# Residual rows to GpSimd, weights' arithmetic spread out, loops unrolled, and down weights read in place

**Profiler page.** How to read it: one execution, slowest core, us unless ns; L and a number is a source line. 1 busy time by engine, 2 the same in 40 slices (tenths; PEclk the granted TensorE clock), 3 DMA queues, 4 the chain that set the end, 5 groups by cost and what they waited for, 6 DMA issues and landing times.

```text
span 329.8 us, 5850 instructions
## 1 busy us (share of the span) xinstructions
PE 269.6 (82%) x1447; PEld 196.0 (59%) x1448; DVE 249.8 (76%) x696; ACT 196.6 (60%) x568; POOL 226.6 (69%) x328
## 2 busy tenths in 40 slices
PE   7999689949865089998998891469699999999883
PEld 5344244435633066556676570458699999999663
DVE  4653969999999999999999598878645556654215
ACT  1467769682443424665565499856366667777324
POOL 2535549999999999999996295477427777754400
PEclk9999799999959569997979876599989999999998
DMA  7442434411000150010114550311101111111084
GB/s 187 89 140 83 130 116 123 143 52 45 0 1 0 44 131 19 18 31 1 34 34 94 140 245 25 104 48 50 40 11 57 48 56 49 48 50 34 33 256 129
DMA packets 34539, 24.20 MB, mean 73 GB/s; under 512 B 12688, under 2 KB 32144, under 8 KB 34384
## 3 DMA queue, kind: packets, MB, share of 16 engines
q1 hardware_dynamic: 31296, 19.43, 20.4%
q0 software_dynamic: 2144, 4.46, 4.4%
q10 hardware_dynamic: 1072, 0.01, 0.2%
HBM read 15.24 MB, written 8.65 MB: 72 GB/s over the span
## 4 chain that ended last, share of the span: by engine, by line
DVE 34%; PE 29%; issue 6%; ACT 6%; DMA 3%; DVEq 1%; POOL 0%; POOLq 0%; ACTq 0%; SPq 0%
PE banks L1717 16%; DVE banks L1272 8%; DVE banks L1254 7%; PE banks L1727 7%; DVE outer L1263 4%; DVE ring L1240 4%; PE banks L1772 2%; PE banks L1673 2%; ACT qs L766 2%; DVE banks L1218 2%; DVE ring L1213 1%; ACT xn L757 1%; DVE ring L1184 1%; DMA gateT<-expert_rows 1%; DVE banks L1190 1%
## 5 line engine op out<-in xcount | busy, mean ns | idle before, releaser
L1645 PE MATMUL banks<-slots_buf,ident 128*128 128x256 f32 (+3 forms) x236 | 58.8, 397 | 16.0 <-POOL slots_buf L119 15.7
L1717 PE MATMUL banks<-slots_buf,states 128*128 (+2 forms) x468 | 60.5, 280 | 3.1 <-DVE slots_buf L1441 1.4
L1645 PEld LDWEIGHTS banks<-slots_buf,ident 128*128 128x128 f32 x236 | 40.1, 206 | 35.2 <-issue 14.9
L1717 PEld LDWEIGHTS banks<-slots_buf,states 128*128 128x128 f32 (+1 forms) x468 | 54.9, 185 | 5.4 <-issue 4.3
L1447 DVE TENSOR_TENSOR slots_buf<-slots_buf,banks 128x384 f32<-128x384 f32 x39 | 21.6, 554 | 34.5 <-ACT slots_buf L799 33.8
L1575 PE MATMUL banks<-front 128*128 128x512 f32 x96 | 44.5, 614 | 3.9 <-ACT qs L628 3.2
L1059 POOL DMA_INDIRECT expert_rows<-ring,dest x32 | 31.4, 981 | 23.0 <-DVE ring L1458 18.2
L1051 POOL DMA_INDIRECT us<-expert_inputs,src x32 | 31.1, 971 | 16.3 <-issue 8.5
L119 POOL TENSOR_TENSOR slots_buf<-states,qn 128x256 f32<-128x256 f32 x59 | 37.7, 678 | 1.4 <-DVE us L1254 1.3
L1727 PE MATMUL banks<-wx,slots_buf 128*128 128x128 f32 (+1 forms) x234 | 33.4, 279 | 2.8 <-issue 2.8
L799 ACT ACTIVATE slots_buf<-banks 128x384 f32<-128x384 f32 x39 | 19.2, 491 | 27.3 <-PE banks L1717 27.3
(11 more groups left out here) (274 smaller groups left out, 559.2 us busy)
## 6 DMA issues: line engine op xcount, KB each, us to landing
qkv_scratch<-qs SPq DMA_DIRECT2D x12, 256.0 KB, 2.3
raw<-qkv_scratch SPq DMA_DIRECT2D x6, 512.0 KB, 3.2
raw<-_ffn_gate_up_weight_dram SPq DMA_DIRECT2D x1, 2816.0 KB, 10.2
x_all<-in_L_attn_x_dram SPq DMA_DIRECT2D x4, 256.0 KB, 4.7
front<-n_L_ffn_down_weight_dram SPq DMA_DIRECT2D x2, 512.0 KB, 5.0
o_scratch<-qs SPq DMA_DIRECT2D x8, 128.0 KB, 1.8
slots_buf<-o_scratch SPq DMA_DIRECT2D x8, 128.0 KB, 2.5
expert_inputs<-qs SPq DMA_DIRECT2D x4, 256.0 KB, 2.3
```

Of the source, the lines that this page charges most:

```text
L1645: mm(output_rows(n, s), ident[:, :], slot_rows(slots, s, first_row(s)), start=(s == 0), stop=(not last_block and s == SLOTS - 1)).then_inc ...
L1717: ins = mm(banks[0:m, bank, q * P:(q + 1) * P], gu_cur[:, k, at + h0:at + h0 + m], rhs, start=True, stop=True)
```

**Timings so far.**

| what | number |
|---|---|
| median of three runs | 331.51 us |
| the profiled execution, its own time | 331.65 us |
| its span in the trace | 329.8 us |
| the items, from the first gate matmul to the last down matmul | 217.45 to 308.25 us |
| TensorE busy between 230 and 240 us, and its granted clock | 7.35 of 10 us, 0.89 |
| TensorE busy between 270 and 280 us, and its granted clock | 10.00 of 10 us, 1.00 |
| VectorE's tile of residual rows (L1474) | 361 ns each |
| GpSimd's like operation on 128x128 elsewhere (L1014) | 538 ns each, median |
| ScalarE between 225 and 305 us: gate and up copy (L787), silu (L799), down copy (L791) | 770, 491, 513 ns each |
| TensorE's waits for the gate and up copy, 216 to 309 us | 1.3 us in all, 3 times |

**Reference program.**

```python
def _L0_ffn_ref(x, norm_weight, router_weight, gate_up_weight, down_weight, residual_alpha):
    normed = _rmsnorm(x, norm_weight)
    probs = softmax(einsum('bsd,ed->bse', normed, router_weight))
    topk_w, topk_idx = top_k(probs, 2)
    combine = ...                                 # the two weights, normalized, by expert
    for e in range(8):
        gu = einsum('bsd,hd->bsh', normed, gate_up_weight[e])
        gate, up = gu[..., :352], gu[..., 352:]
        out_e = einsum('bsh,dh->bsd', silu(gate) * up, down_weight[e])
        moe_out = moe_out + combine[..., e, None] * out_e
    return x + clip(residual_alpha, -0.5, 2.0) * moe_out
...
x = x + layernorm(_L0_ffn_ref(layernorm(x), ...))
```

**Modification.** GpSimd writes the residual rows, one tile after each of its gathers 4 to 19. VectorE's arithmetic of the weights is cut into five pieces, one behind each of the items 1 to 5. The loops of TensorE and ScalarE are written out. The gate and up weights have three buffers. The down weights are no longer copied: one integer, expert plus 8 times tile, is read into one register for an item, and the down matmuls read their weights at the register's place. The next tile is turned between the gate and the up matmuls.

```diff
-            def copy_down(j, k, e): ...
...
+            for j in range(KC):
+                copy_gu(j, expert(j))
+            for j in range(NT):
+                e = expert(j + KC) if j + KC < NT else None
+                gate(j, j % 2, j < 2)
+                if j + KC < NT:
+                    copy_gu(j + KC, e)
...
+                i = j - H_AT
+                if 0 <= i < T:
+                    if i == 0:
+                        pool.wait_ge(std_h_ready, 2)
+                    gp.tensor_scalar(h_all[:, i, :], x_all[:, i, :], x_neg[:, i:i + 1], std_h[:, i:i + 1],
+                                     ALU.add, ALU.mult).then_inc(h_ready, 1)
...
+            dve.wait_ge(std_h_ready, 1)
+            v.reciprocal(std_h[:, :], std_h[:, :]).then_inc(std_h_ready, 1)
...
-            own.link(v.tensor_tensor(item_e[:, :], item_no, passed[:, :], ALU.subtract))
-            v.tensor_scalar(item_ti[:, :], item_e[:, :], NP - 1.0, None, ALU.min).then_inc(experts_ready, 1)
+            own.step(v.tensor_tensor(high[:, :], item_no, passed[:, :], ALU.subtract))
+            own.wait()
+            v.tensor_scalar(item_ti[:, :], high[:, :], NP - 1.0, None, ALU.min).then_inc(experts_ready, 1)
+            own.link(v.tensor_scalar(high[:, :], high[:, :], NP - 1.0, float(NE), ALU.min, ALU.mult))
+            v.scalar_tensor_tensor(item_te[:, :], item_e[:, :], 1.0, high[:, :], ALU.subtract, ALU.add).then_inc(experts_ready, 1)
...
+            for j in range(1, NT):
                 hide(j, j % 2)
                 result(j - 1, t)
                 if j + 2 < NP:
                     rows(j + 2)
+                if j == 1:
+                    dve.wait_ge(exp_done, 2)
+                    own.link(v.tensor_reduce(r_s[:, 5, :], r_p[:, :, :], AX.X, ALU.add))
+                    own.step(v.reciprocal(r_s[:, 5, :], r_s[:, 5, :]))
...
             def tile_of_item(j):
-                return pe.value_load(item_ti[0:1, bass.ds(j, 1)], min_val=0, max_val=NP - 1)
+                return pe.value_load(item_te[0:1, j:j + 1], min_val=0, max_val=NP * NE - 1)
...
-                rhs = xgT[:, bass.ds(t & (XR - 1), 1), :].rearrange("p a n -> p (a n)")
+                rhs = xgT[:, bass.ds((t >> 3) & (XR - 1), 1), :].rearrange("p a n -> p (a n)") if j else xgT[:, 0, :]
                 for bank, at in ((1 + k, 0), (3 + k, HID)):
                     for q, (h0, m) in enumerate(HC):
-                        ins = mm(banks[0:m, bank, q * P:(q + 1) * P], gu_cur[:, k, at + h0:at + h0 + m], rhs,
+                        ins = mm(banks[0:m, bank, q * P:(q + 1) * P], gu_cur[:, j % KC, at + h0:at + h0 + m], rhs,
                                  start=True, stop=True)
+                    if at == 0 and j + 1 < NP:
+                        turn(j + 1)
...
                 for q, (_, m) in enumerate(HC):
-                    ins = mm(banks[:, 5 + k, 0:P], hidden[0:m, k, q * P:(q + 1) * P], down_cur[0:m, k, q, :],
+                    ins = mm(banks[:, 5 + k, 0:P], hidden[0:m, k, q * P:(q + 1) * P],
+                             down_w[0:m, bass.ds(te & (NE - 1), 1), q, :].rearrange("p a n -> p (a n)"),
                              start=(q == 0), stop=(q == 2))
...
+            pe.wait_ge(experts_ready, 3)
+            pe.wait_ge(down_centred, 3 * NE)
+            turn(0)
+            te = tile_of_item(0)
+            before = None
+            for j in range(NT):
+                gate_up(j, te)
+                here, te = te, tile_of_item(j + 1) if j + 1 < NT else None
+                if j:
+                    down(j - 1, before)
+                before = here
+            down(NT - 1, before)
```

More of the change, by code:

```diff
@@ L48 @@
 XR = 16
+KC = 3
+H_AT = 4
 WARM_UP = 5
@@ L288, in build @@
         item_ti = ctx.enter_context(nc.sbuf_tensor("item_ti", [P, NT], I32))
+        item_te = ctx.enter_context(nc.sbuf_tensor("item_te", [P, NT], I32))
         tile_of = sb("tile_of", [P, T, 2])
@@ L333, in build @@
         xgT = slots_buf[:, o1 + 6 * P:o1 + (6 + XR) * P].rearrange("p (k n) -> p k n", k=XR)
-        gu_cur = states_flat[:, 2 * P:2 * P + 2 * GU].rearrange("p (k n) -> p k n", k=2)
-        down_cur = wx[:, :, :].rearrange("p t d -> p (t d)")[:, 0:6 * P].rearrange("p (k j n) -> p k j n", k=2, j=3)
+        gu_cur = states_flat[:, 0:KC * GU].rearrange("p (k n) -> p k n", k=KC)
         y_all = ring[:, 0:NP * P].rearrange("p (t n) -> p t n", t=NP)
@@ L418, in build @@
         xgT_psum, xgT_ready = sem("xgT_psum"), sem("xgT_ready")
-        gu_cur_ready, down_cur_ready = sem("gu_cur_ready"), sem("down_cur_ready")
+        gu_cur_ready = sem("gu_cur_ready")
         gu_psum, gate_done, hid_ready = sem("gu_psum"), sem("gate_done"), sem("hid_ready")
@@ L783, in expert, with copy_gu @@
                 return act.value_load(item_ei[0:1, bass.ds(j, 1)], min_val=0, max_val=NE - 1)
-            def copy_gu(j, k, e):
-                nc.scalar.copy(gu_cur[:, k, :], gu_w[:, bass.ds(e, 1), :].rearrange("p a n -> p (a n)")
+            def copy_gu(j, e):
+                nc.scalar.copy(gu_cur[:, j % KC, :], gu_w[:, bass.ds(e, 1), :].rearrange("p a n -> p (a n)")
                                ).then_inc(gu_cur_ready, 1)
-            def copy_down(j, k, e):
-                nc.scalar.copy(down_cur[:, k].rearrange("p j n -> p (j n)"),
-                               down_w[:, bass.ds(e, 1)].rearrange("p a j n -> p (a j n)")).then_inc(down_cur_ready, 1)
             def gate(j, k, first=False):
@@ L802, in _ @@
             act.wait_ge(gu_in, 16)
-            act.wait_ge(down_centred, 3 * NE)
             act.wait_ge(qk_psum, NH)
[L805 to L830, removed]
+            for j in range(KC):
[5 more added lines that the diff above has]
+                    copy_gu(j + KC, e)
             nc.scalar.activation(gn_s[:, 7:8], all_ones[:, 0:1], ACT.Sqrt)
@@ L1412, in _ @@
             v.tensor_tensor(dest[:, :], dest_f[:, :], in_rows, ALU.add).then_inc(src_ready, 1)
-            dve.wait_ge(experts_ready, 2)
+            dve.wait_ge(experts_ready, 3)
             def tile_of_item(j):
@@ L1465, in _ @@
             rows(2)
[L1466 to L1488, removed]
+            t = tile_of_item(0)
+            for j in range(1, NT):
                 hide(j, j % 2)
@@ L1492, in _ @@
                     rows(j + 2)
-                c = j - 5
-                if c < FT:
+                if j == 1:
+                    dve.wait_ge(exp_done, 2)
+                    own.link(v.tensor_reduce(r_s[:, 5, :], r_p[:, :, :], AX.X, ALU.add))
+                    own.step(v.reciprocal(r_s[:, 5, :], r_s[:, 5, :]))
+                if j == 2:
+                    own.wait()
+                    own.link(v.tensor_tensor(r_s[:, 3, :], r_s[:, 3, :], r_s[:, 5, :], ALU.mult))
+                    own.step(v.tensor_tensor(r_s[:, 4, :], r_s[:, 5, :], r_s[:, 3, :], ALU.add))
+                if j == 3:
+                    own.wait()
+                    own.step(v.reciprocal(r_s[:, 4, :], r_s[:, 4, :]))
+                    own.step(v.tensor_scalar(alpha_sb[:, :], alpha_sb[:, :], -0.5, 2.0, ALU.max, ALU.min))
+                if j == 4:
+                    own.wait()
+                    own.step(v.tensor_scalar(r_s[:, 4, :], r_s[:, 4, :], alpha_sb[:, 0:1], None, ALU.mult))
+                if j == 5:
+                    own.wait()
+                    for k, probability in ((0, 5), (1, 3)):
+                        own.step(v.tensor_tensor(weight[:, :, k], r_s[:, probability, :], r_s[:, 4, :], ALU.mult))
+                c = j - 6
+                if c == 0:
+                    own.wait()
+                if 0 <= c < FT:
                     v.tensor_scalar(diag[:, c, :], ident[:, :], weight[:, c // 2, c % 2:c % 2 + 1], None,
@@ L1695, in _, with turn @@
             ins.then_inc(rows_psum, 1)
-            def turn(t, k, slot, loads, first=False):
-                pe.wait_ge(xg_in[slot], loads)
-                if not first:
+            def turn(t):
+                pe.wait_ge(xg_in[t % RG], 16 * (t // RG + 1))
+                if t >= 2:
                     pe.wait_ge(xgT_ready, t - 1)
-                nc.tensor.transpose(banks[:, 7 * k, 0:P], xg[:, slot, :], ident[:, :]).then_inc(xgT_psum, 1)
+                nc.tensor.transpose(banks[:, 7 * (t % 2), 0:P], xg[:, t % RG, :], ident[:, :]).then_inc(xgT_psum, 1)
@@ L1704, in tile_of_item, with gate_up @@
             def tile_of_item(j):
-                return pe.value_load(item_ti[0:1, bass.ds(j, 1)], min_val=0, max_val=NP - 1)
-            def gate_up(j, k, turned, first=False, early=False):
-                t = 0 if first else tile_of_item(j)
+                return pe.value_load(item_te[0:1, j:j + 1], min_val=0, max_val=NP * NE - 1)
+            def gate_up(j, t):
+                k = j % 2
                 pe.wait_ge(gu_cur_ready, j + 1)
-                pe.wait_ge(xgT_ready, turned)
-                if not first and not early:
+                pe.wait_ge(xgT_ready, min(j + 1, NP))
+                if j >= 2:
@@ L1718, in gate_up, with down @@
```

(11 more changed lines are left out.)

**Forecast.** The prediction took TensorE to bound most of the items' stretch, at 2.11 us an item; removing about 6 us of waits and slow items and adding 0.5 gave 331.5 - 6.0 + 0.5 = 326.0 us, between 323.3 and 329.0.

**Effect.** Change in run time: -2.5%.

The changed kernel takes 323.07 us (median, 322.22 to 323.54); the kernel before took 331.17 us in the same comparison. The ratio is 0.9753 (95% interval 0.9721 to 0.9784): 8.1 us faster. The profiled execution's span fell from 329.8 to 321.7 us.

A forecast was written before the change was run, and what follows sets the result against it.

The forecast's parts named there:

- VectorE's piece: The 2.23 us gap where VectorE writes residual rows and does the weights' arithmetic, and 0.42 us behind it, should go.
- slow items at the low clock behind it: Items right after the gap, gate and up 2.26 instead of 1.33 us and down slow too: some 1.3 us should go.
- the loops' ends: Waits of 1.3 us for ScalarE's copies there should go: ScalarE loses 0.51 us per item, has a third buffer.
- the first items, by the earlier turn: Most of the 0.84 us wait for the second turned tile should go, since the turn comes earlier.
- two more VectorE operations ahead: Two small VectorE operations ahead of the first item add about 0.5 us to the path.
- The small gaps: Part of about 9.4 us of waits, lower clock and small gaps in the items' 90.8 us; no size of their own.
- The rival: Down matmuls' register addresses leave 0.3 us of TensorE's sequencer open per item: 11.7 us back, about 338 us; chance slower 0.08.

**Why the prediction was right in kind and too small in size.**

The main cause: in the items TensorE sets the pace, and the change closed its waits there without taking a matmul away. From the first gate matmul to the matmul behind the last item the time fell from 92.9 to 84.7 us, 8.2 us, while the median fell by 8.1. Two causes of comparable weight carry it. One is VectorE's piece of residual rows and weights' arithmetic. The other is the loops of ScalarE and TensorE. The prediction named both, put the time at 326.0 us (323.3 to 329.0), and the kernel took 323.07, just below that range.

Between the start of the fourth item and the matmul behind the last item the gain is 8.0 us, which the traces split into the first three terms below; the other two lie ahead of it:

| term | predicted | shown |
|---|---|---|
| VectorE's piece | 2.65 | about 3.2 |
| slow items at the low clock behind it | 1.3 | 1.6, in the profiled execution of before |
| the loops' ends, or the loops as a whole | 1.3 | about 3.2 |
| the first items, by the earlier turn | 0.84 | 0.2 |
| two more VectorE operations ahead | -0.5 | -0.1 |

The traces' entries are worked out as follows. Up to the item that began at 237.13 us before and at 233.03 after, 4.0 us were gained from the fourth item on; with the loops alone written out the stretch up to that item fell by 0.8, so 3.2 are put down to VectorE. The next two items took 3.55 and 2.41 us before and 2.21 and 2.11 at the full clock: 1.6. The rest, 2.4, is put down to the loops, which alone written out gave 2.6 there, and with the 0.8 it makes 3.2. The split is one of several: with VectorE's part alone moved, the same items up to that one gained 3.7 us.

- VectorE's piece, predicted as the 2.23 us gap and the 0.42 behind it: right. With this part put back into the changed kernel the gap returned with 2.25 us, the same stretch took 86.9 us in place of 84.7 in the trace, and the kernel 327.1 us, of which the trace, taken at 325.9 us, does not show all. With this part alone changed in the kernel before it took 325.8 as against 331.8 us. With only the weights' arithmetic put back in one piece the gap was 1.19 us and the kernel took 325.1.
- The slow items behind the gap: right for the profiled execution, where the granted clock averaged 0.63 between 237.0 and 240.4 us, most of it at the lower level of 1.2 GHz, after TensorE had stood 2.23 us. (The prediction's 2.26 against 1.33 set a record with its last matmul's tail beside a time from start to start; from start to start it was 2.05.) But three other kernels with gaps of 2.25, 2.07 and 2.08 us kept the full clock, so how often the timed runs paid these 1.6 us stays open.
- The loops: here the prediction failed. It counted "the waits of 1.3 us for ScalarE's copies at the loops' ends", that is, what the list of waits named; the loops cost some 3.2 to 3.5 us, and not by those copies. Both loops alone written out took the stretch from 92.9 to 87.8 us and the kernel to 327.0; less the low clock this is 3.5 us. ScalarE's loop alone written out gave 1.8 of it (the kernel took 329.8 us as against 331.6). The list of waits hides it because a silu that comes 0.4 us late once in two items turns into steps of 0.1 to 0.3 us, most of which are named by no wait, and because the wait at TensorE's jump was put down to a copy although the jump itself costs 0.5 us: the sequencer, which reads the registers and issues the matmuls, reaches the load of the next item's number 0.89 us after its last wait there, and 0.34 elsewhere in the loop. One of the three waits, 0.28 us ahead of the fifth item, stood at no end of a loop and stayed with ScalarE's loop written out. The Trainium skill (Runtime: NRT & Kernel Launch, Instruction fetch mechanics) says that a taken branch to instructions outside the sequencer's window stalls it, and that kernels prefer to be written out. Writing out did pay here, but no such stall stands in these traces as a time of its own: in the kernel before, the branch took 244 and 212 ns at TensorE's two jumps back and 76 where the loop ended, and the next register operation began 0.06 us after it.
- The small gaps: the prediction had worked out 9.4 us of "waits, a lower clock and small gaps" and left the small gaps out of the sum. The 9.4 itself is too small, because the 90.8 us that it starts from end ahead of the last down product, while 81.4 us is the work of all 39: that of 39 gate and up products, 38 down products and 31 turns is 80.7, so 10.1 us were to be had. Over the same stretch the changed kernel took 82.4 us (217.53 to 299.94), 1.7 more than the work, most of it in the first three items.
- The earlier turn: it was to save most of 0.84 us, and the first items gained 0.2. The turn did come earlier and its own wait fell to 0.20 us, but then the third item waited 0.62 us for its turned tile, which VectorE could scale only behind its arithmetic of the items' limits. The profile names a copy of ScalarE's there. With VectorE's part put back the third item began 0.44 us after that tile (0.41 in the changed kernel) and 0.12 us before the same copy ended, so the copy did not hold it.
- The added VectorE operations: 0.5 us was feared, and the first gate matmul began 0.08 us later. One pair of executions does not settle so small a number: over the eight profiles this start lies between 217.36 and 219.18 us.
- The rival, register work for the down address on TensorE's sequencer: 170 ns an item, hidden behind the matmuls; an item took 2.11 us before and after. Only the last item, where no other matmuls cover it, is longer: 4.41 us from its first matmul to the one behind it, and 4.25 with the copies put back.
- Down weights read in place: with the copies put back the kernel took 324.2 us, not to be told from the change as a whole, and the later items kept their 2.11 us. So with the loops written out the copies were not what cost time. The third buffer and the turn's new place were not taken back one by one; the small steps went with both loops written out and two buffers, so the buffer was not needed for those.

The parts overlap: VectorE's part alone gave 6.0 us and the loops alone 4.8, together more than the 8.1 us, and their intervals are wide (0.9761 to 0.9913 and 0.9773 to 0.9937 of 331.8 us). In the traces they gave 5.5 and 5.1 us of the stretch, 2.4 more than the 8.2 together; most of that overlap is the 1.6 us of low clock, which each of the two runs was without.

**What to carry to other kernels.**

Where one engine sets the pace, take its time per unit of work from an undisturbed stretch, multiply it by the number of units, and take the whole difference to the measured stretch as what can be gained; the list of waits names only part of it. Look for a period in the steps (every second item, every fourth, every eighth) and set it beside the passes of every engine's loop, not only those of the engine that waits. Long side work of an engine that feeds the pacing one belongs in pieces smaller than that engine's free time per unit, or on an engine that runs ahead.

**What the runs showed of the hardware.**

- A loop's jump costs unequally. Its compare and branch took 244 and 212 ns at TensorE's two jumps back, 76 ns where that loop ended, and 45 ns (median) on ScalarE, while the whole step was 0.5 us on TensorE and 0.4 us once a pass on ScalarE, whose passes also load four integers into registers (278 ns each). The Trainium skill (Advanced Engine Details and Errata, Control Flow Timing) gives about 108 ns for a compare and branch; neither engine's rows show that.

```profile
L818 ACTq COMPARE_BRANCH  x17: 40/45/58, 230.1 to 304.2; - x17
```

```profile
L1745 PEldq COMPARE_BRANCH  x3: 76/212/244, 246.1 to 281.9; - x3
```

The rows are of the kernel before, ScalarE's sequencer and then TensorE's (count, ns min/median/max, first and last start).

- After a standstill of some 2.1 to 2.25 us among the items TensorE's granted clock fell to its lower level in one of four profiles and stayed full in three. The four are four different kernels, one execution each.
- GpSimd wrote a 128x128 tile of residual rows in 0.45 us between two gathers of 0.97 us each, and no turn waited for a gather because of it.
